# A four-layer graph network on one core: row scales carried by a product in the third node stage, edge features loaded a group ahead, setup reordered

## The chip, the cores and the metric

The kernel runs on one core of a Trainium2 chip. The time is device microseconds of one launch: the median of 3 runs was 4004.23 us (3977.79 to 4006.18). The engines are PE (matrix products), DVE (vector), ACT (scalar functions), POOL (here nearly only an issuer of DMAs) and SP (an issuer of DMAs). They have one instruction queue each and meet through semaphores.

## The reference, cut to what matters

There are 50,000 nodes and 50,000 edges sorted by destination; a row has 128 fp32 features. Four layers follow each other, each as a sum over edges and a layer norm:

```python
edge_index = jnp.stack([src, dst])
x = _layernorm(x + L0(x, edge_attr_7, node_vec1, edge_weight1, src, dst, ...))
x = _layernorm(x + L1(x, edge_index, edge_type_8, ...))
x = _layernorm(x + L2(x, node_vec1, node_vec1_n2, src, dst))
x = _layernorm(x + L3(x, edge_index, edge_attr_64, edge_weight, ...))

def L2(weight, cj, ci, src, dst):
    msgs = (weight * cj)[src]
    h = segment_sum(msgs, dst, num_segments=weight.shape[0])
    return h * ci
```

L1 sends the row x[src] through the matrix of the edge's type (8 types), averages per type and destination, and adds over types. L3 computes `ef = (relu(edge_attr @ We1 + be1) @ We2 + be2) * sigmoid(w * Wt + bt)` for each edge, which does not depend on x. The scale `ci` of L2 is `node_vec1_n2`, one number for each node.

## The kernel before, in words

Nodes and edges are cut into T = 392 tiles of 128 rows, and 98 groups of 4 tiles. The stages run one after the other, with a barrier between them:

- `constants_stage` loads the weights (21 DMAs on SP, one queue), builds the identity and masks on POOL, and makes bias rows on DVE in a chain of small dependent steps.
- `order_stage` loads the destinations twice, compares neighbours on DVE and counts the falls with one PE product. If there are none (as here), it copies six lists inside DRAM, and waits for them.
- `index_stage` works on the lists, mostly on DVE in one dependent chain (`link` makes every step wait for the one before). For each of the 8 types it counts the edges of an edge's destination by a forward and a backward scan; `is_rel` holds for each tile and type which edges have it.
- `edge_stage` 0 and 1 do the edges of the first two layers; `node_stage` 0 and 1 add their sums to x and normalise.
- `group_stage` 2 and 3 do the edges of L2 and L3, a group at a time. POOL gathers the rows (4 indirect DMAs a group, two groups of buffers). Stage 2 also computes L3's `ef` beside it, since its own work is small: SP loads a group's 64 edge features and its weights (`load_raw`, two buffers), PE multiplies them (`features`, then `features2` one step later), DVE weighs them (`weigh`), SP stores them.
- `node_stage` 2 and 3 are the node parts of L2 and L3.

A stage is written as one `step` function for each engine, and `walk_groups` calls it for each group (the middle ones in a hardware loop, four groups a turn). So an engine's order is the order of the calls in its step, with `g.back(n)` for the group n steps earlier. SP's step of group stage 2 is `load_raw(g)`, `store_features(g.back(2))`, `store(g.back(4))`; `load_raw(g)` waits on `e_h1`, which PE raises after `features`, and `store_features` on `e_ef`, which DVE raises after `weigh`. POOL's gather of group g waits on `consumed` of group g-2.

In node stage 2 a step does this. DVE's `mark` (L1725) builds `place`, a 0/1 matrix from row numbers; PE (L1687) multiplies it with the 4 tiles of edge sums into a PSUM bank `p_y` of a ring of four; DVE's `make` (L1755) computes p_y * scale + x into `y`; DVE takes statistics of `y` (L1769, L1779); ACT takes the root (L1607) and writes the normed rows (L1619); ACT stores them. SP and POOL load the sums (L1559), POOL loads x (L1575). Node stages 1 and 3 have no `make`: there PE adds x with an identity product into the bank, and statistics and norm read the bank. Node stage 3 adds twice x (L1696) and a bias term (L1697), each one product of 512 columns.

Of the kernel before, what the change touches and what calls it, by code (L numbers as in the profile page):

```python
# [166 lines left out]
def order_stage(nc, c, A, S):  # L167


    with ExitStack() as ctx:  # L170
# [6 lines left out]
        worst = sb("worst", [P, 1])  # L177
        p_flag = ctx.enter_context(nc.psum_tensor("p_flag", [P, 512], FP32))
        loaded, v, voted, ready = sems(nc, ctx, "order", "loaded", "dve", "voted", "ready")
        with nc.Block() as block:  # L180
# [6 lines left out]
            def _(dve):  # L187
                dve.wait_ge(loaded, 32)
# [8 lines left out]
            @block.tensor  # L197
            def _(pe):
                pe.wait_ge(v, 3)
                pe.matmul(p_flag[0:1, 0:1], worst[:, :], c.ones[:, 0:1], start=True, stop=True).then_inc(voted, 1)  # L200

        keys_i = sb("keys_i", [P, CHUNK], I32)
# [16 lines left out]
        with nc.Block() as block:  # L219
            @block.sync  # L220
            def _(sp):
                unsorted = sp.value_load(c.falls[0:1, 0:1], min_val=0, max_val=P)
# [29 lines left out]
                with sp.Else():  # L252
# [3 lines left out]
                    sp.wait_ge(small_in, 16 * (len(LISTS) + 1))  # L256

            @block.vector
            def _(dve):
                unsorted = dve.value_load(c.falls[0:1, 0:1], min_val=0, max_val=P)  # L260
# [37 lines left out]
                with dve.Else():  # L298
                    dve.nop()

            @block.gpsimd
            def _(pool):
                unsorted = pool.value_load(c.falls[0:1, 0:1], min_val=0, max_val=P)
# [20 lines left out]


def constants_stage(nc, c, A):

    with ExitStack() as ctx:
        loaded, zeroed, made, split, blanked, padded = sems(
            nc, ctx, "const", "loaded", "zeroed", "made", "split", "blanked", "padded")  # L330

        def sb(name, shape, dt=FP32):
            return ctx.enter_context(nc.sbuf_tensor(f"const_{name}", shape, dt))

        root = sb("root", [3, 2, D])
        bias = sb("bias", [3, 3, D])
        low = sb("low", [3, 3, D], BF16)
        part = sb("part", [3, 3, 3, D])
        rows = sb("rows", [3, 3, D])
        loads = [  # L340
            (c.w0[:, :], A["L0_gnn_W"][:, :]),
            (c.we9[0:RAW, :], A["L0_gnn_We"][:, :]),
            (c.we9[RAW:RAW + 1, :], A["L0_gnn_b"]),
            (c.we9[RAW + 1:K9, :], A["L0_gnn_be"]),
            (c.w1[:, :, :], A["L1_gnn_weight"].rearrange("r f g -> f r g")),
# [17 lines left out]
        with nc.Block() as block:  # L363
            @block.sync
            def _(sp):
                sp.wait_ge(padded, 3)
                for dst, src in loads:
                    sp.dma_start(dst, src).then_inc(loaded, 16)
# [1590 lines left out]
```

## Time and profile before

| | |
|---|---|
| runs | 3977.79, 4006.18, 4004.23 us |
| the profiled execution | 4006.47 us, its span 4004.5 us |
| setup (constants, order, index) | about 0 to 175 us |
| edge 0, node 0 | to 685, to 1065 us |
| edge 1, node 1 | to 1987, to 2276 us |
| group 2, node 2 | to 2866, to 3198 us |
| group 3, node 3 | to 3713, to 4004 us |
| mean granted TensorE clock | 0.937 |

The stage borders were read from the first and last instructions of the stages' lines. Durations of a windows row are busy time, which can lie beside the busy time of other engines; dividing by a stage's 98 groups gives the work of one group. PEclk is the granted clock: 1.00 is 2.4 GHz and 0.50 is 1.2 GHz. In names the trace leaves out digits (`we9` is `we`). The rows on which the argument rests stand in their own section below.

### The profile page before, as it was taken

The numbers are of one execution on the slowest core, as the hardware profiler recorded it, in microseconds if no ns is written. First come the engines' busy times: TensorE is split into PE (matmuls) and PEld (weight loads), VectorE is DVE, ScalarE is ACT, GpSimd is POOL, SyncE is SP. The second block draws the span as 40 slices with busy tenths as digits, with TensorE's granted clock in tenths as the row PEclk, the third lists the DMA queues.
The fourth block names the chain that finished last, engine by engine and source line by source line (L and its number), as shares of the span: only waits on it lengthen the run. The fifth ranks groups of instructions, "written<-read, shape, count | busy, mean of one in ns | idle before, by whom it ended". The sixth has DMA issues, their size and how long they took to land. (4 is left out here: it accounts for less than half of the span.)

```text
span 4004.5 us, 110493 instructions
## 1 busy us (share of the span) xinstructions
PE 3411.0 (85%) x19003; PEld 2474.7 (62%) x19155; DVE 3014.4 (75%) x12217; ACT 2063.7 (52%) x6178; POOL 1931.5 (48%) x2461
## 2 busy tenths in 40 slices
PE   1299998999799999999887788888666599999898
PEld 1288887988655555555555454455455488888554
DVE  5898987888799999999877534333599845554898
ACT  0033333777677777777665533333355522222566
POOL 0177775222344444444333466666433277776333
PEclk9999999999999999999999999999755599999999
DMA  5155555777422222222298655544588645554887
GB/s 192 27 112 110 111 110 116 213 213 212 139 58 57 57 57 57 57 57 57 73 283 267 214 162 163 158 153 153 183 239 238 207 142 157 156 157 148 250 277 249
DMA packets 506617, 604.83 MB, mean 151 GB/s; under 512 B 84996, under 2 KB 342156, under 8 KB 506208
## 3 DMA queue, kind: packets, MB, share of 16 engines
q0 software_dynamic: 94080, 233.17, 23.1%
q1 hardware_dynamic: 341894, 242.30, 20.0%
q10 hardware_dynamic: 70560, 128.48, 9.2%
q14 instruction: 59, 0.48, 0.0%
q8 instruction: 24, 0.39, 0.0%
HBM read 370.66 MB, written 248.60 MB: 155 GB/s over the span
## 5 line engine op out<-in xcount | busy, mean ns | idle before, releaser
L1219 POOL DMA_INDIRECT group_gathered<-rows,group_idx x784 | 744.0, 949 | 354.4 <-issue 216.3
L998 PE MATMUL edge_p_z<-w,edge_xT 128*128 128x512 f32 x1568 | 747.7, 599 | 0.0
L1096 DVE SCALAR_TENSOR_TENSOR edge_pick<-edge_p_z,is_rel,edge_pick 128x128 f32<-128x128 f32 x2352 | 642.4, 344 | 23.6 <-issue 13.3
L813 POOL DMA_INDIRECT edge_gathered<-rows,edge_idx x392 | 375.2, 957 | 489.3 <-PE edge_p_T L976 469.5
L1687 PE MATMUL node_p_y<-node_sumrows,node_place 128*128 128x128 f32 x2352 | 439.9, 341 | 198.6 <-DVE node_place L1725 123.1
L1687 PEld LDWEIGHTS node_p_y<-node_sumrows,node_place 128*128 128x128 f32 x2352 | 372.5, 238 | 381.1 <-issue 186.1
L1021 PEld LDWEIGHTS edge_p_sum<-edge_msg,edge_one_hot 128*128 128x128 f32 x3136 | 439.1, 191 | 194.4 <-issue 89.0
L813 POOL DMA_INDIRECT edge_gathered<-in_x_aug,edge_idx x392 | 371.8, 949 | 298.2 <-ACT edge_idx L797 194.0
L1021 PE MATMUL edge_p_sum<-edge_msg,edge_one_hot 128*128 128x132 f32 (+1 forms) x3136 | 480.2, 276 | 2.4 <-DVE edge_acc L1123 2.4
L998 PEld LDWEIGHTS edge_p_z<-w,edge_xT 128*128 128x128 f32 x1568 | 258.1, 190 | 207.0 <-DVE edge_pick L1096 174.2
L1619 ACT ACTIVATE node_out<-node_y,node_shift,node_rstd 128x128 f32<-128x128 f32 x784 | 322.6, 482 | 58.2 <-DVE node_shift L1796 56.7
L1575 POOL DMA_DIRECT2D node_x<-rows x294 | 157.8, 537 | 401.9 <-DVE node_y L1755 126.4
L1461 DVE TENSOR_SCALAR group_totals<-group_carry,joins,group_totals 128x1 f32<-128x1 f32 x196 | 53.5, 273 | 352.7 <-ACT group_totals L1313 351.0
L1619 ACT ACTIVATE node_out<-node_p_y,node_shift,node_rstd 128x128 f32<-128x128 f32 x784 | 293.8, 455 | 41.7 <-DVE node_shift L1796 38.2
L933 ACT ACTIVATE edge_pick<-edge_p_z,is_rel 128x128 f32<-128x128 f32 x784 | 244.7, 363 | 123.1 <-PE edge_p_z L998 68.8
L1725 DVE TENSOR_TENSOR node_place<-ramp,node_of 128x512 f32<-128x512 f32 x392 | 268.3, 685 | 24.2 <-PEq L87 16.9
L922 ACT ACTIVATE edge_one_hot<-edge_away,inv_cols,minus_inv 128x256 f32<-128x256 f32 x392 | 235.3, 600 | 83.8 <-ACT edge_away L918 80.9
L976 PE MATMUL edge_p_T<-ident,edge_gathered 128*128 128x128 f32 x784 | 230.0, 293 | 52.5 <-DMA edge_gathered<-in_x_aug,edge_idx 28.0
L1123 DVE SCALAR_TENSOR_TENSOR edge_acc<-edge_out,goes_on,edge_p_sum 128x132 f32<-128x132 f32 (+1 forms) x784 | 270.3, 345 | 0.3
L1607 ACT ACTIVATE node_std<-node_moments,eps 128x4 f32<-128x4 f32 x392 | 116.6, 297 | 283.9 <-ACT node_out L1619 178.2
L885 ACT COPY edge_xT<-edge_p_T 128x128 f32<-128x128 f32 x392 | 104.0, 265 | 306.0 <-PE edge_p_sum L1021 235.6
L1287 ACT ACTIVATE group_h<-group_p_e,cols 128x512 f32<-128x512 f32 x98 | 67.4, 687 | 355.0 <-PE group_p_tw L1359 355.0
(237 smaller groups left out, 7444.2 us busy)
## 6 DMA issues: line engine op xcount, KB each, us to landing
rows<-node_out ACTq DMA_DIRECT2D x294, 256.0 KB, 3.1
node_x<-rows POOLq DMA_DIRECT2D x294, 256.0 KB, 4.0
tight<-group_out SPq DMA_DIRECT2D x196, 256.0 KB
node_sumrows<-tight SPq DMA_DIRECT2D x588, 64.0 KB, 3.5
sums<-edge_out SPq DMA_DIRECT2D x392, 66.0 KB
node_x<-in_x_aug POOLq DMA_DIRECT2D x98, 264.0 KB, 3.1
sums<-edge_out SPq DMA_DIRECT2D x392, 64.0 KB
features_at<-group_ef SPq DMA_DIRECT2D x98, 256.0 KB
```

Source lines behind the costliest of these rows:

```text
L813: pool.indirect_dma_start(gathered[:, t.slot, :], None, rows_in, bass.IndirectOffsetOnAxis(ap=idx[:, t.slot:t.slot + 1], axis=0))\
L922: act.activation(one_hot[:, t.j, :], away[:, t.b, :], ACT.Relu, bias=c.inv[:, t.col()], scale=c.minus_inv[:, t.col()]).then_inc(hot, 1)
L933: ins = act.activation(pick[:, r, t.b, :], p_z[t.b][:, r, :], ACT.Copy, scale=c.is_rel[:, bass.ds(t.n, 1), r])
L976: pe.transpose(p_T[t.b], gathered[:, t.slot, 0:D], c.ident[:, :]).then_inc(turned, 1)
L998: ins = pe.matmul(p_z[t.b][:, rels, :], x, c.w1[:, rels, :], start=True, stop=True)
L1021: ins = pe.matmul(p_sum[t.slot % n_sum][:, half, :], one_hot[:, t.j, half * P:half * P + P], rows, start=True, stop=True)
L1096: dve.scalar_tensor_tensor(pick[:, r % 2, j, :], p_z[j][:, r, :], c.is_rel[:, bass.ds(t.n, 1), r], pick[:, r % 2, j, :], ALU.mult, ALU.add ...
L1123: dve.scalar_tensor_tensor(acc[:, 0:wide], out[:, t.slot, 0:wide], c.goes_on[:, t.col()], p_sum[t.slot % n_sum][:, 1, :], ALU.mult, ALU.ad ...
L1219: pool.indirect_dma_start(gathered[:, g.b, k, :], None, rows_in, bass.IndirectOffsetOnAxis(ap=idx[:, g.slot, k:k + 1], axis=0))\
L1619: ins = act.activation(out[:, s, k, :], src, ACT.Identity, bias=shift[:, s, k:k + 1], scale=rstd[:, s, k:k + 1])
L1687: ins = pe.matmul(p_y[s][:, k, :], place[:, g.b, k, :], sumrows[:, s, k, :], start=k == 0, stop=layer == 2 and k == QUAD - 1)
L1725: dve.tensor_tensor(place[:, g.b, :, :], c.ramp[:, None, 0:P].to_broadcast([P, QUAD, P]), c.node_of[:, g.tiles()][:, :, None].to_broadcast ...
```

## The change

Four things are changed.

1. Node stage 2. The scales no longer multiply on DVE after the sums. POOL loads a group's 512 scales as one row (`load_scale`, 2 KB, into one partition of a zeroed tile); PE spreads them to all partitions by a product with a matrix of ones (`spread_scale`, 512 columns, into one of two banks); `mark` then builds `place` as (ramp == node_of) * scale, four instructions in place of one; PE adds x by an identity product of 512 columns; `make` and the tile `y` are gone, and statistics and norm read the bank. POOL's load of x now waits on `summed` instead of `made`. A memset of `scale_row` on DVE precedes the stage, and POOL waits for it.
2. Group stage 2. SP loads the raw features of group g+1 in the step of group g.
3. Setup. `constants_stage` is gone; its work stands in the second block of `order_stage`, the weights ahead of the list copies on SP, DVE's chain behind the branch, so that the first block (the test of the order) runs first. `scale2_cols` is no longer loaded.
4. Index stage. The sums over types: the carry is added type by type (8 instructions of 392 columns), the two sides are added once, masked once, and folded in halves (4, 2, 1 types) instead of reduced with a stride. `is_rel` is laid out type by type, so that its writes and reads are along tiles.

```diff
 # order_stage, second block
             @block.sync
             def _(sp):
+                sp.wait_ge(padded, 3)
+                for dst, src in loads:
+                    sp.dma_start(dst, src).then_inc(const_in, 16)
                 unsorted = sp.value_load(c.falls[0:1, 0:1], min_val=0, max_val=P)
...
+                sp.wait_ge(const_in, 16 * len(loads))
...
 # DVE of that block: 8 memsets ahead of the branch, and behind it
+                dve.wait_ge(const_in, 16 * len(loads))
+                dve.reciprocal(c.inv_deg[:, :], c.inv_deg[:, :])
...
 # index_stage
-                        dve.tensor_tensor_scan(run[:, r, way], seg, masks[:, r, way], 0.0, ALU.mult, ALU.add)
+                        dve.tensor_tensor_scan(runs[side][:, r, way], seg, masks[:, r, way], 0.0, ALU.mult, ALU.add)
...
-                    link(dve.tensor_tensor(tmp[:, :, :], through[:, None, :].to_broadcast([P, REL, T]),
-                                           carryC[:, :, None].to_broadcast([P, REL, T]), ALU.mult))
-                    link(dve.tensor_tensor(tmp[:, :, :], tmp[:, :, :], run[:, :, :], ALU.add))
-                    link(dve.tensor_tensor(tmp[:, :, :], tmp[:, :, :], masks[:, :, :], ALU.mult))
-                    link(dve.tensor_reduce(total[:, side, :], tmp[:, :, :].rearrange("p r t -> p t r"), AXX, ALU.add))
-                link(dve.scalar_tensor_tensor(total[:, 0, :], total[:, 0, :], -1.0, total[:, 1, :], ALU.add, ALU.add))
+                    for r in range(REL):
+                        last = dve.scalar_tensor_tensor(runs[side][:, r, :], through[:, :], carryC[:, r:r + 1],
+                                                        runs[side][:, r, :], ALU.mult, ALU.add)
+                    link(last)
+                link(dve.tensor_tensor(run[:, :, :], run[:, :, :], back[:, :, :], ALU.add))
+                link(dve.tensor_tensor(run[:, :, :], run[:, :, :], masks[:, :, :], ALU.mult))
+                for n in (4, 2, 1):
+                    link(dve.tensor_tensor(run[:, 0:n, :], run[:, 0:n, :], run[:, n:2 * n, :], ALU.add))
+                link(dve.tensor_scalar(total[:, 0, :], run[:, 0, :], -1.0, None, ALU.add))
...
-                    ins = dve.tensor_scalar(c.is_rel[:, :, r], p_cols[0][:, :], float(r), None, ALU.is_equal)
+                    ins = dve.tensor_scalar(c.is_rel[:, r, :], p_cols[0][:, :], float(r), None, ALU.is_equal)
...
 # group_stage, SP
+                if layer == 2:
+                    load_raw(Group(0, 0, 4))
                 def step(g):
                     if layer == 2:
-                        load_raw(g)
+                        load_raw(g.back(-1))
                         store_features(g.back(2))
                     store(g.back(4))
...
 # node_stage, POOL
+                def load_scale(g):
...
+                    wait(pool, spread, g.n + 1 - NODE_RING)
+                    pool.sem_inc(passed_pool, 1)
+                    pool.dma_start(scale_row[0:1, g.slot, :, :].rearrange("a k p -> a (k p)"),
+                                   c.scale2_row[bass.ds(g.n * SPAN, SPAN)]).then_inc(scale_in[g.slot], 16)
...
 # PE
+                def spread_scale(g):
...
+                    pe.wait_ge(scale_in[g.slot], 16 * g.round + 16)
+                    wait(pe, placed, g.n - 1)
+                    pe.matmul(p_scale[g.b][:, :, :], c.ones[:, :], scale_row[:, g.slot, :, :], start=True, stop=True)\
+                        .then_inc(spread, 1)
...
+                    if layer == 2:
+                        ins = pe.matmul(p_y[s][:, :, :], c.ident[:, :], x[:, s, :, :], start=False, stop=True)
...
+                        if layer == 2:
+                            spread_scale(g.back(-1))
                         place_sums(g)
...
 # DVE, mark
+                    if layer == 2:
+                        dve.wait_ge(spread, g.n + 1)
+                        for k in range(QUAD):
+                            ins = dve.scalar_tensor_tensor(place[:, g.b, k, :], c.ramp[:, 0:P],
+                                                           c.node_of[:, bass.ds(g.n * QUAD + k, 1)],
+                                                           p_scale[g.b][:, k, :], ALU.is_equal, ALU.mult)
+                        ins.then_inc(placed, 1)
+                        return
...
 # DVE, make (now for layer 0 alone)
-                            ins = dve.scalar_tensor_tensor(y[:, s, k, :], p_y[s][:, k, :], c.scale2[:, col],
-                                                           x[:, s, k, :], ALU.mult, ALU.add)
```

On SP, at the start of group stage 2 (raw loads are `group_raw`, stores of the features `features_at`), the order was:

```order
658 L1232 DMA group_raw<-by_dst_raw 64x512
659 L1233 DMA group_raw<-by_dst_weight 1x512
660 L1232 DMA group_raw<-by_dst_raw 64x512
661 L1233 DMA group_raw<-by_dst_weight 1x512
662 L1232 DMA group_raw<-by_dst_raw 64x512
663 L1233 DMA group_raw<-by_dst_weight 1x512
664 L1240 DMA features_at<-group_ef 128x512
```

and now is:

```order
656 L1221 DMA group_raw<-by_dst_raw 64x512
657 L1222 DMA group_raw<-by_dst_weight 1x512
658 L1221 DMA group_raw<-by_dst_raw 64x512
659 L1222 DMA group_raw<-by_dst_weight 1x512
660 L1221 DMA group_raw<-by_dst_raw 64x512
661 L1222 DMA group_raw<-by_dst_weight 1x512
662 L1221 DMA group_raw<-by_dst_raw 64x512
663 L1222 DMA group_raw<-by_dst_weight 1x512
664 L1229 DMA features_at<-group_ef 128x512
```

Four loads stand ahead of the first store of features, where there were three; from there on every raw load stands one store of features and one store of rows earlier than before.

On DVE, in the first steps of node stage 2 (`node_place` is the place matrix, `node_y` the scaled rows plus x), the order was:

```order
1217 L1725 TENSOR_TENSOR node_place<-ramp,node_of 128x512 x2
1218 L1755 SCALAR_TENSOR_TENSOR node_y<-node_p_y,scale,node_x 128x128 x4
1219 L1769 BN_STATS node_stats<-node_y 128x6 x4
1220 L1779 BN_AGGR node_moments<-node_stats 128x2 x4
1221 L1725 TENSOR_TENSOR node_place<-ramp,node_of 128x512
1222 L1755 SCALAR_TENSOR_TENSOR node_y<-node_p_y,scale,node_x 128x128 x4
```

and now is:

```order
1216 L1737 MEMSET node_scale_row 128x2048
1217 L1756 SCALAR_TENSOR_TENSOR node_place<-ramp,node_of,node_p_scale 128x128 x8
1218 L1798 BN_STATS node_stats<-node_p_y 128x6 x4
1219 L1808 BN_AGGR node_moments<-node_stats 128x2 x4
1220 L1756 SCALAR_TENSOR_TENSOR node_place<-ramp,node_of,node_p_scale 128x128 x4
1221 L1798 BN_STATS node_stats<-node_p_y 128x6 x4
```

A group's one wide and four narrow instructions became four narrow ones, and nothing stands any longer between PE's product and the statistics.

On PE, the first steps of node stage 2 now read (before, a step was the four products `node_p_y<-node_sumrows,node_place` alone):

```order
854 L1684 MATMUL node_p_scale<-node_scale_row,ones 128x512 x2
855 L1706 MATMUL node_p_y<-node_sumrows,node_place 128x128 x4
856 L1714 MATMUL node_p_y<-node_x,ident 128x512
857 L1684 MATMUL node_p_scale<-node_scale_row,ones 128x512
858 L1706 MATMUL node_p_y<-node_sumrows,node_place 128x128 x4
```

The spreading product of the next group stands ahead of a group's own products.

## Rows read from the trace of the kernel before

**Rows 1.** Windows view, group stage 2 and node stage 2; the column line first.

```profile
core 0: us, PE busy (x) PEld busy (x) DVE busy (x) ACT busy (x) POOL busy (x), PEclk, DMA share, GB/s
2276.00:2866.00 590.00, 472.40 (x1934) 285.32 (x1960) 219.77 (x690) 220.26 (x491) 374.37 (x397) 0.93 0.49 154
2866.00:3198.00 332.00, 202.99 (x784) 174.70 (x784) 298.80 (x1468) 191.71 (x491) 102.30 (x192) 0.50 0.78 231
```

**Rows 2.** Windows view, steady stretches of node stages 1, 2 and 3; same columns.

```profile
2030.00:2230.00 200.00, 162.59 (x755) 101.41 (x772) 145.84 (x772) 121.90 (x352) 75.18 (x141) 0.99 0.91 276
2900.00:3150.00 250.00, 156.17 (x605) 134.66 (x605) 232.35 (x1137) 147.47 (x379) 81.18 (x152) 0.50 0.81 239
3760.00:3960.00 200.00, 197.70 (x844) 110.47 (x843) 183.20 (x848) 127.17 (x354) 75.67 (x142) 1.00 0.90 278
```

**Rows 3.** Lines view, node stage 2: busy us, mean ns | idle before, releaser.

```profile
L1687 PE MATMUL node_p_y<-node_sumrows,node_place 128*128 128x128 f32 x784 | 203.0, 440 | 131.7 <-DVE node_place L1725 116.0 <-DMA node_sumrows<-tight 15.7
...
L1755 DVE SCALAR_TENSOR_TENSOR node_y<-node_p_y,scale,node_x 128x128 f32<-128x128 f32 x392 | 109.8, 343 | 6.6 <-PE node_p_y L1687 6.6
...
L1725 DVE TENSOR_TENSOR node_place<-ramp,node_of 128x512 f32<-128x512 f32 x96 | 65.5, 683 | 0.7
```

**Rows 4.** Waits view, 2277 to 2866 us: total us, times, longest us.

```profile
PE group_p_e L1358 <- DMA group_raw<-by_dst_weight: 110.9, 55, 14.8
...
POOL group_gathered L1219 <- PE group_p_acc L1398: 95.3, 80, 3.6
```

**Rows 5.** Timeline of SP's DMA issues, 2500 to 2512 us: start, duration, what.

```profile
2501.42 0.34 SPq L1240 DMA_DIRECT2D features_at<-group_ef  x1
...
2503.59 0.51 SPq L1232 DMA_DIRECT2D group_raw<-by_dst_raw  x1
```

**Rows 6.** Timeline of POOL, first and last issues of three stages.

```profile
1986.86 0.57 POOL L1575 DMA_DIRECT2D node_x<-rows  x1 [31.43 <-POOLq L87]
...
2277.16 0.99 POOL L1219 DMA_INDIRECT group_gathered<-rows,group_idx  x1 [20.10 <-ACT group_idx L1279]
...
2841.61 0.94 POOL L1219 DMA_INDIRECT group_gathered<-rows,group_idx  x1 [0.30 <-issue]
...
2862.49 0.57 POOL L1575 DMA_DIRECT2D node_x<-rows  x1 [19.93 <-POOLq L87]
...
3200.11 0.99 POOL L1219 DMA_INDIRECT group_gathered<-rows,group_idx  x1 [21.45 <-ACT group_idx L1279]
...
3690.62 0.94 POOL L1219 DMA_INDIRECT group_gathered<-rows,group_idx  x1 [0.30 <-issue]
```

**Rows 7.** Timeline of the setup, SP and DVE, 0 to 45 us.

```profile
1.54 0.39 SPq L368 DMA_DIRECT2D w<-in_L_gnn_W  x1
...
9.74 0.43 SPq L368 DMA_DIRECT2D scale<-in_scale_cols  x1
...
12.36 2.60 DVE L398 RECIPROCAL inv_deg<-inv_deg 128x392 f32<-128x392 f32 x1 [9.47 <-DMA scale<-in_scale_cols]
...
23.36 0.81 SPq L184 DMA_DIRECT2D pair<-in_dst  x2
...
30.09 0.85 SPq L254 DMA_DIRECT2D by_dst_dst<-in_dst  x1
...
43.79 1.30 SPq L664 DMA_DIRECT2D dsti<-by_dst_dst  x3
```

**Rows 8.** Timeline of DVE in the index stage, 56 to 158 us.

```profile
56.71 0.57 DVE L529 SCALAR_TENSOR_TENSOR digits<-digits,first 128x392 f32<-128x392 f32 x1
...
86.27 2.27 DVE L558 TENSOR_SCALAR masks<-typf 128x392 f32<-128x392 f32 x8
...
99.00 3.42 DVE L581 TENSOR_TENSOR tmp<-through,carryC 128x3136 f32<-128x3136 f32 x1
...
115.16 7.03 DVE L565 TENSOR_TENSOR_SCAN run<-same,masks 128x392 f32<-128x392 f32 x8
...
151.57 5.77 DVE L609 TENSOR_SCALAR is_rel<-p_cols 128x392 f32<-128x392 f32 x8
```

**Rows 9.** Page, DMA packets of the whole run.

```profile
DMA packets 506617, 604.83 MB, mean 151 GB/s; under 512 B 84996, under 2 KB 342156, under 8 KB 506208
```

More of the change, by code:

```diff
@@ L187, in _ @@
             def _(dve):
+                dve.memset(one[:, :], 1.0)
                 dve.wait_ge(loaded, 32)
@@ new lines, in _ @@
+                dve.wait_ge(split, steps)
+                dve.wait_ge(shaped, 4)
+                dve.tensor_scalar(rows[:, :, :], thirds[:, 0, :, :], c.ident[0:3, 0:1], None, ALU.mult).then_inc(split, 1)
+                for k in (1, 2):
+                    dve.wait_ge(split, steps + k)
+                    dve.scalar_tensor_tensor(rows[:, :, :], thirds[:, k, :, :], c.ident[0:3, k:k + 1], rows[:, :, :],
+                                             ALU.mult, ALU.add).then_inc(split, 1)
+                dve.wait_ge(split, steps + 3)
@@ L301, in _ @@
+                dve.tensor_copy(c.bias3[:, :, :], rows[:, :, :])
+                dve.wait_ge(blanked, 1)
+                for j in range(3):
+                    dve.tensor_copy(c.bias_all[0:3, j, :, :], rows[:, j:j + 1, :].to_broadcast([3, QUAD, D]))
+                dve.tensor_scalar(c.twice[:, :], c.ident[:, :], 2.0, None, ALU.mult)
+                dve.memset(c.ones3[:, :], 1.0)
+                dve.memset(c.ones16[:, :], 1.0)
             @block.gpsimd
             def _(pool):
+                pool.memset(c.ident[:, :], 0.0).then_inc(zeroed, 1)
@@ L450, in index_stage @@
         run = sb("run", [P, REL, T])
-        tmp = sb("tmp", [P, REL, T])
+        back = sb("back", [P, REL, T])
+        runs = (run, back)
         through = sb("through", [P, T])
@@ L564, in _ @@
                     for r in range(REL):
-                        dve.tensor_tensor_scan(run[:, r, way], seg, masks[:, r, way], 0.0, ALU.mult, ALU.add)
+                        dve.tensor_tensor_scan(runs[side][:, r, way], seg, masks[:, r, way], 0.0, ALU.mult, ALU.add)
                     link(dve.tensor_tensor_scan(through[:, way], seg, seg, 1.0, ALU.mult, ALU.mult))
-                    dve.tensor_copy(ends[:, 0, :, None], run[:, :, end])
+                    dve.tensor_copy(ends[:, 0, :, None], runs[side][:, :, end])
                     link(dve.tensor_copy(ends[:, 1, :, None], through[:, None, end].to_broadcast([P, REL, 1])),
@@ L933, in pick_first @@
                         ins = act.activation(pick[:, r, t.b, :], p_z[t.b][:, r, :], ACT.Copy,
[L934 removed]
+                                             scale=c.is_rel[:, r, t.col()])
                     ins.then_inc(picked, 1)
@@ L1687, in place_sums @@
                             ins = pe.matmul(p_y[s][:, k, :], place[:, g.b, k, :], sumrows[:, s, k, :],
-                                            start=k == 0, stop=layer == 2 and k == QUAD - 1)
-                    if layer in (1, 3):
+                                            start=k == 0, stop=False)
+                    if layer > 0:
                         pe.wait_ge(x_in[s], x_in.base[s] + 16 * g.round + 16)
@@ L1710, in _ @@
             def _(dve):
+                if layer == 2:
+                    dve.memset(scale_row[:, :, :, :], 0.0).then_inc(blanked, 1)
                 def mark(g):
```

212 lines of the change are left out of this document (93 added, 119 removed).

## The prediction, as it was put on record before the changed kernel ran

> **What bounds the kernel now.** I read the windows view by stages first, then the waits and the lines inside the stages that the change touches, then timelines. A stage cannot overlap with the next, so each has its own bound, and a gain in a stage is worth its full size.
>
> *Node stage 2.* The windows view of the stages shows 332 us, DVE busy for 298.8 of them and the granted clock at 0.50 [rows 1]. In its steady part DVE is busy 93% (232.35 of 250), and POOL issued 152 DMAs, two a group, so 76 groups took 3.29 us each. The steady parts of node stages 1 and 3 have 141 and 142 such DMAs in 200 us: 2.84 and 2.82 us a group. These two differ in PE work (163 and 198 us busy) and DVE work (146 and 183), but not in pace, DMA share (0.91 and 0.90) or rate (276 and 278 GB/s) [rows 2]. I read from this that they are bound by their DMA traffic, which is the same 768 KB a group in node stage 2, and that node stage 2 is not (0.81, 239 GB/s): there DVE is the bound. PE's idle time, 116.0 us of it ended by `node_place`, is the same fact seen from PE [rows 3].
>
> *Group stage 2.* The waits view shows PE waiting 110.9 us in 55 waits for the raw features (the weights' load is the second of the pair), and POOL waiting 95.3 us for PE to release gathered rows [rows 4]. SP's timeline shows why: the raw load is issued 2.2 us behind the store of the features, and that store had to wait for PE's step to end [rows 5]. So PE waits for a load that PE's own last step held back. POOL's 392 gathers took from 2277.16 to 2841.61, 564.5 us; the same 392 gathers in group stage 3 took from 3200.11 to 3690.62, 490.5 us, that is 1.25 us each without a gap [rows 6].
>
> *Setup.* SP loads the constants from 1.54, the order test begins at 23.36 when DVE's chain (from 12.36) has ended, the list copies run from 30.09 to 43.79 with DVE idle [rows 7]. The index stage is one DVE chain.
>
> **The change part by part.**
>
> *Group stage 2.* The raw load moves ahead by a step. Its wait on `e_h1` is then for the features of group g-1 and met by the start of PE's step g-1, so it needs no new wait; the store of features and the store of rows queued behind it on SP have waits of their own that end later. The load gains a step of some 5 us, against waits of 110.9 / 55 = 2.0 us each. So PE's waits go. What is late next: PE's busy time is 472.4 / 98 = 4.82 us a group, part of it at the lower clock (0.93 in the mean), and POOL's floor is 4 x 1.25 = 5.0 us. POOL becomes the bound, as in group stage 3. DMA share is 0.49 [rows 1] and would be near 0.56. Gain: 564.5 - 490.5 = **74 us**. Bounds: 0 if the load is still late, 74 at most.
>
> *Node stage 2, DVE.* Removed are the wide place instruction (683 ns) and the four of `make` (343 ns each, 109.8 us in all); added are four of the same kind that read PSUM (the spread scales), which I price at the same 109.8 us [rows 3]. DVE's busy time falls by 65.5 us to about 233 in 98 groups, 2.4 us each, under the 2.84 of the DMAs. *PE.* Added are two products of 512 columns a group. Node stage 3 has just this load (four narrow, two wide) and takes 197.7 us for 71 groups, 2.8 us each at clock 1.00 [rows 2]. *ACT* reads a bank in place of `y`, as in the two sister stages. So the stage should run as its sisters do. From the first load of x to the first gather of the next stage it takes 3200.11 - 2862.49 = 337.6 us, node stage 1 took 2277.16 - 1986.86 = 290.3 us [rows 6]. Gain 47.3 us.
>
> Two costs are new. The scale row: 2 KB a group in 16 pieces. By bytes it is 0.3% of 768 KB, by packets 2.4% (16 against 768 KB / 1.19 KB = 645, with the page's mean packet, 604.83 MB / 506617) [rows 9]; over 98 x 2.84 = 278 us that is 1 to 7 us. I take 3, nearer to the bytes, since the pieces are short. POOL's third issue, 0.54 us, is hidden: POOL is busy 76 of 200 us [rows 2]. The start: a memset of 2048 columns, then the scale's landing and a product come before the first `place`, in the time in which x and the sums landed anyway (3.5 us, from the first load at 2862.49 to the stage's first product at 2866 [rows 1, 6]). If nothing of it overlapped it would be two such landings. Between 0 and 7 us; I take 3.5, one landing. Net **-41 us**, between -32 and -47.
>
> *Setup.* The order test now starts at about 1 instead of 23.36. The 6.7 us from 23.36 to 30.09 end at about 7.5. There SP issues the 20 loads (1.54 to 9.74, 8.2 us, up to about 15.7), reads the flag (under 1 us), and issues the copies, which take 43.79 - 30.09 = 13.7 us as before. The first index load goes at about 30.2. DVE's chain began 10.8 us behind the first issue and took at most the 11.0 us from 12.36 to 23.36, so it ends at about 7.5 + 21.8 = 29.3 at the latest, just under the copies [rows 7]. Gain 43.8 - 30.2 = **13.6 us**, between 8 (if loads and copies disturb each other) and 15.
>
> *Index stage.* A side's combining took 115.16 - 99.00 = 16.2 us, so 32.3 for both, and 0.6 for the instruction that joined them (of the kind at 56.71). New for a side: eight of 392 columns with two tensor inputs, between 0.57 us (one alone, 56.71) and 0.43 (an eighth of the wide one at 99.00, 3.42 us) each. I take 0.48: 3.9 us. Once: two of 3136 columns at 3.42 (6.9), folds of 1568, 784 and 392 columns at that rate (1.8, 1.0, 0.6), one of 0.4. Together 7.9 + 10.7 = 18.6. Gain **14.3 us** [rows 8]. `is_rel`: eight instructions took 5.77 us, 0.72 each, while the eight that make `masks` (both ends in SBUF, written in a row) took 2.27, 0.28 each. The new ones write in a row but still read PSUM. Bounds: 3.5 us gained, or nothing; I take 0.48 each, the pace of the two-input form, so 5.8 - 3.9 = **1.9 us** [rows 8]. The Trainium skill (VectorE: DVE Perf Modes, "The perf-mode tier table") says that an fp32 operand in PSUM keeps such an instruction at its lowest rate. By that rule the pace of `masks` is out of reach, and by the pace of `masks` the sum would be 1.6 us more.
>
> *At nothing.* Edge stage 1 reads `is_rel` as one column a time, before and after, so the wide layout costs it nothing. The lost load of `scale2` is counted above.
>
> **Sum.** 74 + 41 + 13.6 + 14.3 + 1.9 = 144.8 us. The profiled execution took 4006.47 us (span 4004.5), 2.2 above the median. 4006.5 - 144.8 = 3861.7; I forecast **3862 us**, about 3860 on the scale of the median. A measurement of this kernel tells about 1% from no change (its three runs lie 0.7% apart).
>
> **Rivals.**
>
> *A, slower: PE stays at 1.2 GHz in node stage 2.* Before, the whole stage ran at 0.50 [rows 1], where PE waited for DVE in every group [rows 3]. In the new step DVE's `mark` waits for PE's spread and PE's products wait for `mark`, so PE could again stop in each group, at the lower level. At 1.00 the load is 197.7 / 71 = 2.8 us a group [rows 2]; at 0.50 it is 5.6, or 549 us for 98 groups, about 215 more than the 337.6 of now. Total 4006.5 - 104 + 215 = 4118. It decides from the point at which PE's share at the low level lifts its 2.8 us above the DMAs' 2.84 and the start's slack, that is with a tenth of the stage or more at 1.2 GHz. Against it: node stage 1 has the level 0.99 with PE busy only 81% of its time (162.59 of 200) [rows 2], and a PE that needs 5.6 us a group never stops. 4%. The Trainium skill (TensorE: Matmul & The Clock Gate, "HAM oscillation") describes a PE that is thrown back to the low clock by a wait in each round; by that rule this case would show itself as described here, and the row at 0.50 agrees with it for the kernel before.
>
> *B: group stage 2 finds another wait.* `weigh`, the ring of two `ef` buffers or SP's in-order stores could hold PE a little in each step, and then release gathers late. Half of the gain: 3862 + 37 = 3899. For it: SP's queue still has three kinds of work. Against: the two waits of rows 4 are the ones that PE's late start explains, and the pace of the gathers in group stage 3 was held with as many kinds of work. 15%.
>
> *C: node stage 2 is bound by the loop mark, spread, products, statistics* at about 3.05 us a group in place of 2.84, so 20 us less gain: 3882. DVE's 2.4 us and PE's 2.8 must overlap well for the forecast; node stage 3 does it with similar sums. 14%.
>
> *D: the raw load is not earlier in fact*, for SP itself is late: its step would still end with a store that waits for PE's step. The group stage keeps its time: 3862 + 74 = 3936. Against: the wait is 2.0 us and the move is worth a step. 6%.
>
> **How the numbers follow.** Forecast 61%, A 4%, B 15%, C 14%, D 6%. The likeliest case has its own range: setup and index 24 to 34, node 32 to 47, group 66 to 74, and 15 us for the spread of runs, so 3835 to 3890. B and C reach to 3905. Range 3836 to 3906, with D and A left out. Faster by over 1% (under 3964): 0.95, since B, C and D are faster too; within 1%: 0.01; slower: 0.04.
>
> **What would show each step.** Group stage 2: gathers 1.25 us apart from first to last, some 491 us, and no row of PE waiting for `group_raw`; wrong if POOL still waits for `group_p_acc` by more than 20 us. Node stage 2: PEclk near 1.00, DMA share 0.90, 2.85 us a group, DVE near 230 us; A shows as PEclk 0.50 with PE near 100% busy, C as a DMA share near 0.84. Setup: first `dsti` load near 30, and edge stage 0 some 30 us earlier. Index: the first side's combining near 4 us. The prediction is wrong if the stages that nothing touches (edge 0 and 1, node 0, 1 and 3, group 3) change by more than 5 us.

## The result, and the profile of the changed kernel

The changed kernel takes 3848.32 us (median of 4 runs, 3845.15 to 3855.75), the kernel before 3998.86 us beside it (4 runs, 3977.79 to 4006.18): ratio 0.9634, 95% interval 0.9594 to 0.9675. The forecast was 3862 us, the range 3836 to 3906. The profiled execution took 3849.06 us with a span of 3847.5 us, so it is compared with 4006.47 and 4004.5.

POOL issues the first transfer of every stage, so its timeline cuts the span into stages. After, with the same stages as [rows 6]:

```profile
149.06 1.14 POOL L802 DMA_INDIRECT edge_gathered<-in_x_aug,edge_idx  x1 [141.04 <-DVE edge_one_hot L1063]
...
1957.50 0.57 POOL L1571 DMA_DIRECT2D node_x<-rows  x1 [31.87 <-POOLq L87]
...
2238.89 0.99 POOL L1208 DMA_INDIRECT group_gathered<-rows,group_idx  x1 [19.78 <-ACT group_idx L1271]
...
2729.09 0.94 POOL L1208 DMA_INDIRECT group_gathered<-rows,group_idx  x1 [0.30 <-issue]
...
2750.28 0.54 POOL L1581 DMA_DIRECT2D node_scale_row<-in_scale_row  x1 [20.25 <-DVE node_scale_row L1737]
...
3043.01 1.01 POOL L1208 DMA_INDIRECT group_gathered<-rows,group_idx  x1 [19.46 <-ACT group_idx L1271]
```

Cut in this way for both kernels (us; a stage goes from its first POOL issue to the next stage's):

| stage | before | after | difference | forecast |
|---|---|---|---|---|
| setup and index stage | 177.7 | 149.1 | -28.6 | -29.8 |
| edge stage 0, node stage 0 | 894.9 | 895.4 | +0.6 | 0 |
| edge stage 1 | 914.3 | 913.0 | -1.3 | 0 |
| node stage 1 | 290.3 | 281.4 | **-8.9** | 0 |
| group stage 2 | 585.3 | 511.4 | -73.9 | -74 |
| node stage 2 | 337.6 | 292.7 | -44.9 | -41 |
| group stage 3, node stage 3 | 804.4 | 804.5 | +0.1 | 0 |
| span | 4004.5 | 3847.5 | -157.0 | -144.8 |

Of the 12.2 us beyond the forecast, 8.9 lie in a stage that nothing touches and 3.9 in node stage 2. By the medians the gain is 150.5 us, against 144.8 forecast.

The windows view of after, for group stage 2, node stage 2, its steady part, and the steady part of node stage 1 (columns as in [rows 1]):

```profile
2240.00:2748.00 508.00, 451.79 (x1960) 276.51 (x1960) 215.21 (x684) 220.17 (x488) 370.99 (x391) 0.99 0.57 178
2752.00:3040.00 288.00, 270.06 (x1176) 158.65 (x1176) 241.79 (x1372) 176.46 (x491) 154.90 (x292) 0.97 0.86 268
2790.00:2990.00 200.00, 193.68 (x853) 113.29 (x852) 175.25 (x996) 127.11 (x356) 112.05 (x212) 1.00 0.90 280
1990.00:2190.00 200.00, 167.43 (x812) 104.02 (x811) 151.54 (x804) 126.53 (x368) 78.40 (x147) 0.99 0.95 289
```

In node stage 2 POOL now issues three transfers a group, so x212 is 70.7 groups in 200 us, 2.83 us each, against 3.29 in [rows 2]. The granted clock went from 0.50 to 1.00, PE is busy 97% of the steady part and the DMA share is 0.90. Three resources are high there at once; the experiments show what that means.

In group stage 2 the raw wait is left once, 14.8 us at the stage's start (the longest of its 55 waits in [rows 4] is this one too), and POOL has no gap beyond the 0.3 us behind each gather. The waits view of that stage (compare [rows 4]), then POOL's timeline in its middle:

```profile
POOL group_gathered L1208 <- issue: 78.3, 257, 0.3
...
PE group_p_acc L1390 <- DMA group_gathered<-rows,group_idx: 42.0, 56, 2.2
POOL group_gathered L1208 <- PE group_p_acc L1390: 40.8, 134, 0.3
```

```profile
2502.17 0.94 POOL L1208 DMA_INDIRECT group_gathered<-rows,group_idx  x1 [0.31 <-PE group_p_acc L1390]
2503.42 0.94 POOL L1208 DMA_INDIRECT group_gathered<-rows,group_idx  x1 [0.30 <-issue]
```

PE now waits for gathered rows, and the gathers are 1.25 us apart: 490.2 us from the first to the last (2238.89 to 2729.09). The prediction called itself wrong if POOL waited for `group_p_acc` by more than 20 us, and that row reads 40.8. But its 134 waits are 0.3 us each, which is also the gap behind a gather that waits for nothing (257 of 0.3 us), and the pace is the 1.25 us of group stage 3. So PE holds up no gather, and the line was drawn on a total where it should have been drawn on a wait's length (up to 3.6 us in [rows 4]).

### The profile page after: what moved, and what is told of

Read it like the earlier page. It is cut to its first block and busy times, and to the rows that moved or that the text cites. A ratio compares the mean times of both kernels' runs of the same rounds, so it can differ in the third digit from the quotient of the medians.

```text
span 3847.5 us, 111771 instructions
## 1 busy us (share of the span) xinstructions
PE 3463.5 (90%) x19546; PEld 2455.6 (64%) x19547; DVE 2942.1 (76%) x12134; ACT 2053.8 (53%) x6178; POOL 1978.0 (51%) x2559
## 2 busy tenths in 40 slices
DMA packets 509611, 604.86 MB, mean 157 GB/s; under 512 B 88116, under 2 KB 345148, under 8 KB 509200
## 3 DMA queue, kind: packets, MB, share of 16 engines
q1 hardware_dynamic: 341750, 242.10, 20.8%
## 5 line engine op out<-in xcount | busy, mean ns | idle before, releaser
L1629 ACT ACTIVATE node_out<-node_p_y,node_shift,node_rstd 128x128 f32<-128x128 f32 x1176 | 442.0, 456 | 51.9 <-DVE node_shift L1825 45.0
L1706 PEld LDWEIGHTS node_p_y<-node_sumrows,node_place 128*128 128x128 f32 x2352 | 298.4, 193 | 267.7 <-issue 111.3
L1706 PE MATMUL node_p_y<-node_sumrows,node_place 128*128 128x128 f32 x2352 | 338.8, 286 | 62.3 <-DMA node_sumrows<-sums 29.9
L1798 DVE BATCH_NORM_STATS2 node_stats<-node_p_y 128x6 f32<-128x128 f32 x1176 | 260.6, 283 | 69.1 <-PE node_p_y L1712 47.8
L1105 DVE TENSOR_TENSOR edge_out<-edge_acc,edge_p_sum 128x132 f32<-128x132 f32 (+1 forms) x784 | 222.4, 284 | 11.0 <-PE edge_p_sum L1010 7.3
L1305 ACT COPY group_totals<-group_p_acc 128x512 f32<-128x512 f32 x196 | 114.9, 586 | 189.7 <-PE group_p_acc L1393 189.7
```

The source lines that it names most:

```text
L1629: ins = act.activation(out[:, s, k, :], src, ACT.Identity, bias=shift[:, s, k:k + 1], scale=rstd[:, s, k:k + 1])
L1706: ins = pe.matmul(p_y[s][:, k, :], place[:, g.b, k, :], sumrows[:, s, k, :], start=k == 0, stop=False)
L1798: ins = dve.bn_stats(stats[:, s, k, :], src)
```

## The experiments

### Each part undone alone

**The raw load back in its own step.**

```diff
-                        load_raw(g.back(-1))
+                        load_raw(g)
```

> The changed kernel with one edit: group stage 2 loads the raw features in their own step again. Theory (the raw load was late by 2.0 us a group, and behind it POOL's gathers set the pace): group stage 2 goes from 511.4 back to about 585 us, PE waits for group_raw 55 times or so for about 110 us, POOL waits for group_p_acc about 95 us, no other stage moves: 3848 + 74 = 3922 us. Rival (the shorter stage came from what the earlier index and setup leave behind, or from chance): under 10 us. For node stage 1, which lost 8.9 us with no edit to it: if that is a property of executions and not of the change, it can read anything between 281 and 290 us here; if the earlier raw load of the next stage did it, it reads 290.

3918.42 us (median of 4), 70.1 above after. Group stage 2 went from 511.4 to 575.0 us and no other stage moved by more than 2.0. The waits view of the whole stage in this kernel:

```profile
PE group_p_e L1347 <- DMA group_raw<-by_dst_weight: 105.5, 70, 14.8
...
POOL group_gathered L1208 <- PE group_p_acc L1387: 83.4, 82, 3.6
```

Both waits of [rows 4] are back with this edit alone. The stage is 10 us shorter than in the kernel before, though its text is the same. In the kernel before with a spare product in node stage 2 (below), it took 594.6 us, again with the same text. With the late load the stage's length differs between executions by up to 20 us, with the early load it read 507.9 to 512.7 in ten profiles. Why it varies with the late load was not tried.

**The node stage of before in the changed kernel** (four `make` instructions, no spread, no identity product):

> The changed kernel with the node stage of the kernel before: four per-group instructions that make the scaled rows of x, a wide place instruction, no spread scale, no identity product. Theory (DVE bound the stage, now the DMA traffic does): node stage 2 goes from 292.7 back to about 337 us, DVE about 300 us busy, DMA share 0.81, granted clock 0.50: 3848 + 45 = 3893 us. Rival (part of the 44.9 us is the same unexplained drift that node stage 1 shows with 8.9): only some 36 us.

3899.00 us, 50.7 above after. Its windows view for node stage 2 and the steady part:

```profile
2749.00:3080.00 331.00, 202.33 (x784) 173.89 (x784) 298.84 (x1468) 191.74 (x491) 102.43 (x192) 0.51 0.77 231
2790.00:3040.00 250.00, 156.02 (x606) 134.59 (x606) 232.17 (x1136) 147.52 (x380) 80.95 (x152) 0.50 0.80 239
```

The stage took 337.95 us (337.6 before), so the 45 us are the edit's and no drift. Node stage 3, with no edit, took 298.2 us in this execution, against 292.4 in after.

**The constants ahead of the order test again.**

> The changed kernel with the constants loaded and prepared ahead of the order test again. Theory (the list copies now run beside DVE's preparation chain): the first index load goes back from 29.99 to about 43.8, the setup up to the first gather from 149.1 to about 162.9, +13.8 us in the time. Rival (DVE's chain and the copies slow each other when they overlap): less than 13, since the copies alone would be faster than 13.5 us.

3863.77 us (2 runs), 15.5 above after; the first gather moved from 149.06 to 161.95, 12.9 us. That is less than the 13.8 expected, as the rival had it, but not for the rival's reason: the copies did not get faster when DVE's chain ran elsewhere. They took 14.0 us here (first copy at 29.58, first index load at 43.58) and 13.5 in the changed kernel, and the first index load moved by 13.6.

**The index sums combined as before** (three instructions of 3136 columns and a strided reduction for each side):

> The changed kernel with the combining of the index sums of the kernel before (three instructions of 3136 columns and a reduction for each side); the wide is_rel is kept. Theory (one DVE chain, each instruction counts in full): setup plus index up to the first gather goes from 149.1 to about 162.3 us, +13.2 (15.1 measured less the 1.9 of is_rel), and nothing else moves. Rival (part of the chain is hidden behind transfers): clearly under 13.

3866.37 us (2 runs), 18.1 above after; the first gather at 164.19. Of these 15.1 us, 2.2 are the list copies, which landed later in this execution (first index load at 32.23 in place of 29.99), so the index work itself is 12.9 us. The four undone parts sum to 70.1 + 50.7 + 15.5 + 18.1 = 154.4 us, against 150.5 us for the whole. The layout of `is_rel` (1.9 us) was undone in none of them. So they add up to within a few us, which is what the medians of repeated runs differ by, as is to be expected of stages that don't overlap.

### What bounds group stage 2 now

```diff
-                    for k in range(QUAD):
+                    for k in range(QUAD - 1 if layer == 2 else QUAD):
```

> The changed kernel, but group stage 2 gathers three of the four tiles of a group and its fourth product reads the third's rows again; the fourth gather is what is left out. Theory (POOL's gathers at 1.25 us set the pace of 5.0 us a group there): POOL's floor falls to 3.75 us and the stage falls to PE's own pace, 451.79 us of work for the stage or about 4.6 us a group at most: 511.4 to 430-460 us, and PE then waits for little. Rival (another wait or PE itself sets the 5.0 us): the stage stays within 10 us of 511. Everything else as it was, node stage 1 included if its length does not depend on this.

The stage fell from 511.4 to 445.2 us (whole kernel 3786.75, one run). Its windows row:

```profile
2241.00:2686.00 445.00, 427.75 (x1960) 268.45 (x1960) 217.90 (x687) 220.06 (x488) 279.40 (x294) 0.98 0.58 189
```

With 294 gathers in place of 392 PE is busy 96% (427.75 of 445): POOL was the bound, and PE is next, 66 us below it.

### What bounds node stage 2

**The kernel before with a spare product** of 256 columns a group, to see whether the clock had a part:

```diff
+                    if layer == 2:
+                        pe.matmul(spare[:, 0:2 * P], c.ident[:, :], c.ramp[:, :], start=True, stop=True)
```

> The kernel before with a spare product of 256 columns a group in node stage 2, whose result nobody reads. It asks whether the granted clock of 0.50 had a part in that stage's 337.6 us. Theory (DVE, busy 93% of the steady part, was the bound and PE waited): the stage stays at 337 us within 4, whatever level the clock takes, since PE's extra 0.1 to 0.2 us a group fits into its waits. Rival (PE at 1.2 GHz held the stage in part): if the level rises to near 1.00 the stage shortens by over 10 us; if the level stays it lengthens by some 10 to 20 us (98 spare products on the path).

```profile
2862.00:3190.00 328.00, 182.24 (x980) 137.72 (x980) 298.66 (x1468) 190.10 (x487) 102.80 (x192) 0.89 0.77 232
```

The granted clock rose from 0.50 [rows 1] to 0.89, with 196 more product instructions PE was busy 20.8 us less, and the stage took 337.2 us, as before (337.6). The low clock cost the kernel before nothing; DVE, busy 298.8 us before and 298.7 here, was the bound. The run says something of the clock too. The waits views of PE from 2900 to 3150 us, of the kernel before and of this one:

```profile
PE node_p_y L1687 <- DVE node_place L1725: 93.8, 76, 1.8
```

```profile
PE node_p_y L1689 <- DVE node_place L1729: 110.9, 76, 2.3
```

PE waits for DVE in each of the 76 groups in both, and longer here (1.46 us a wait, against 1.23), with the granted clock at 0.90 in this stretch, against 0.50. So a wait in every group did not by itself hold PE at the low level.

**Four kernels that take a load off the changed stage.** The scale left out, the x loads left out, the product of x left out, and the last two together. Each is one execution. The cuts show the edits for the x loads and for the product:

```diff
-                    load_rows(g)
+                    if layer != 2 or (isinstance(g.i, int) and g.i == 0 and g.k < NODE_RING):
+                        load_rows(g)
```

```diff
-                        ins = pe.matmul(p_y[s][:, :, :], c.ident[:, :], x[:, s, :, :], start=False, stop=True)
```

> The changed kernel, but node stage 2 leaves the scale out: no scale rows are loaded, no spreading product, and the place matrix is made by one wide instruction from SBUF as in its sister stages; the identity product of x stays. It prices the spreading. Theory (the scale costs its start, a memset and a landing, and next to nothing in the steady part, where the DMA traffic rules): 292.7 falls by 3 to 6 us, nearly all of it before the first product, and the pace stays at 2.8 us a group. Rival (the scale rows' packets or the extra product cost in each group): 2.83 falls to 2.75 or less and the stage by 10 us or more.

> The changed kernel, but node stage 2 loads the rows of x for its first four groups alone and uses those again afterwards; the other loads, a third of the stage's bytes, are left out. Theory (the stage is bound by its DMA traffic at 2.83 us a group, 0.90 share): it goes faster, down to what PE needs, some 2.6 to 2.7 us a group, 292.7 to about 275 us, with the DMA share near 0.65. Rival (the loop of mark, spread, products and statistics, or PE's 2.8 us itself, sets the pace): unchanged within 4 us at 2.8 us a group.

> The changed kernel, but node stage 2 does not add x: the identity product is left out, all loads stay. Theory (DMA traffic bound): unchanged, 2.83 us a group and 290 to 293 us, with PE's busy time down by some 50 us in the stage. Rival (PE, busy 193.7 of 200 us in the steady part, is the bound or an equal one): 2.83 falls to about 2.6, the stage to about 272 us.

> The changed kernel, but node stage 2 neither loads x after its first four groups nor adds it: the x traffic and the identity product are left out together. Each alone took 8 to 9 us off the stage (283.7 without the loads, with PE busy 99%; 284.8 without the product, at a DMA share of 0.93). Theory (DMA traffic and PE are two nearly equal bounds, and the loop of mark, spread, products and statistics lies well below both): with both relieved it goes much faster, to DVE's 2.4 us a group, 245 to 262 us. Rival (the loop bounds it just below, at about 2.7): no more than 3 us below 283.

The windows view of the steady 200 us: first after as it is in a second execution, then without the scale, without the x loads, without the product, and without both:

```profile
2798.00:2998.00 200.00, 192.75 (x853) 113.64 (x852) 175.81 (x996) 126.47 (x355) 112.68 (x213) 1.00 0.89 281
```

```profile
2793.00:2993.00 200.00, 153.44 (x743) 91.80 (x743) 154.96 (x811) 127.20 (x372) 79.15 (x148) 1.00 0.94 290
```

```profile
2790.00:2990.00 200.00, 198.55 (x882) 117.20 (x881) 179.72 (x1031) 131.13 (x369) 77.43 (x147) 1.00 0.61 193
```

```profile
2792.00:2992.00 200.00, 148.99 (x722) 93.81 (x720) 178.17 (x1021) 129.43 (x364) 113.98 (x215) 1.00 0.93 285
```

```profile
2797.00:2997.00 200.00, 147.89 (x735) 87.37 (x734) 180.16 (x1033) 130.83 (x369) 77.42 (x147) 1.00 0.62 192
```

The pace of a group is read from DVE's timeline, where one reciprocal starts in each group: from the 11th to the 91st it is 80 groups (in after from 2790.89 to 3017.03 us, without the scale from 2790.82 to 3009.04).

| node stage 2 | us a group | stage | DMA share | PE busy of 200 | DVE busy of 200 |
|---|---|---|---|---|---|
| after (two executions) | 2.83, 2.82 | 292.7, 291.8 | 0.90, 0.89 | 194, 193 | 175, 176 |
| no scale | 2.73 | 281.4 | 0.94 | 153 | 155 |
| no x loads | 2.72 | 283.7 | 0.61 | 199 | 180 |
| no product of x | 2.77 | 284.8 | 0.93 | 149 | 178 |
| neither loads nor product | 2.72 | 280.7 | 0.62 | 148 | 180 |

The stage as it is reads 290.6 to 293.3 us in seven profiles, so 8 us are clear of the noise. Each removal brings 8 to 11 us and no more, and the two together bring 12. With neither loads nor product, PE and the transfers have room, and something else holds the pace. PE's waits view of that kernel names DVE:

```profile
PE node_p_y L1707 <- DVE node_place L1755: 64.3, 94, 1.3
```

PE waits for `place` in nearly every group. If this were a loop (the prediction's rival C: mark, spread, products, statistics), DVE would wait for PE in turn. It does not. This is all that DVE waits for from 2797 to 2997 us:

```profile
DVE node_rstd L1816 <- issue: 5.2, 18, 0.3
DVE node_moments L1807 <- ACT node_std L1618: 4.1, 24, 0.2
DVE node_moments L1807 <- DVE node_stats L1797: 2.2, 13, 0.2
```

No wait is for PE or for a transfer, and none is longer than 0.3 us. So DVE itself is the bound, as in the kernel before, and PE's wait is that fact seen from PE. Its floor is 2.72 us a group: 2.45 of busy time (180.16 us in 73.5 groups) and 0.27 between its own instructions. In the kernel before the same gaps were 0.23 a group (250 - 232.35 us over 76 groups, [rows 2]).

This also says what holds the other kernels. Without the x loads the pace is the same 2.72 us, and there too DVE waits for neither PE nor a transfer. PE is busy 199 of 200 us there, but with 51 us less of PE work (neither loads nor product) the pace did not change, so PE did not hold it; at most it lay level with DVE. Without the product PE waits 17.0 us for the scale's row and 6.0 for the sums, and DVE waits 2.4 us for PE: there the pace lies between DVE's floor and the transfers. Without the scale DVE has less to do and waits for PE, and PE waits for the sums, at a DMA share of 0.94; the waits of DVE and PE from 2793 to 2993 us:

```profile
DVE node_stats L1778 <- PE node_p_y L1709: 24.1, 42, 1.7
```

```profile
PE node_p_y L1701 <- DMA node_sumrows<-tight: 27.7, 38, 1.6
```

PE also waits 17.2 us for ACT there, so that the transfers are the bound of that kernel is likely and not shown. So DVE's floor, PE's work (2.7 us a group) and, as it seems, the transfers lie within 4% below the stage's 2.83 us. A kernel that relieves DVE alone was not tried. My expectations for the x loads (275 us), the product (unchanged) and both (245 to 262) all missed, for each took one bound as alone and DVE's floor as its busy time.

The price of the scale, 292.7 - 281.4 = 11.3 us, was expected at 3 to 6. The pace gives most of it, 98 x 0.10 = 9.7 us, so the rival was right: it costs in each group. The start adds little: the first reciprocal comes 14.2 us behind the stage's first issue, and 13.4 without the scale. Which of its transfer, its product and its longer `mark` costs the most was not separated. The transfer is more than the prediction took it for: the whole run has 509611 DMA packets, and 506473 without the scale, which is 32 packets a group.

### Node stage 1, which nothing touches

No experiment was made for it, but each profile holds it. It took 290.3 us in the profiled execution of the kernel before, and in the 13 others 276.3 to 285.8 us: 277.9 in the kernel before with the spare product (same text up to there), 281.4 and 285.8 in two executions of the changed kernel. The windows view of that stage in the spare-product kernel:

```profile
1990.00:2190.00 200.00, 170.99 (x821) 106.03 (x822) 150.93 (x804) 123.33 (x357) 79.87 (x151) 0.99 0.95 290
```

151 issues are 75.5 groups, 2.65 us each, at a DMA share of 0.95, against 2.84 us and 0.91 in [rows 2]. So the 8.9 us are a difference between executions, and the profile shown of before had the slowest. Why the transfers go faster in one execution than in another is open.

### Could the setup give more?

The five loads that DVE's chain reads first, then the list copies, then the other fifteen:

```diff
+        first = loads[10:14] + loads[19:20]
+        rest = loads[0:10] + loads[14:19]
```

> The changed kernel with the setup's loads split: the five that DVE's preparation chain reads (the bias rows and inv_deg) go first, then the list copies, then the other fifteen, which DVE no longer waits for. Theory (the stretch up to the first index load is SP's 20 loads, 6.95 to 15.1 us, then 13.5 us of copies): first index load at 22 to 24 us in place of 30 to 32, everything after it earlier by that much, 8 us off the time (0.2%). Rival (copies and loads share the DMA queues, so the copies land later by what the loads moved behind them cost): first index load at 28 to 30, gain of 2 us or less.

> The changed kernel itself once more, to stand beside the split setup on the same chip and to see how much a stage's length changes from one execution to the next. Theory for node stage 1 (it varies between executions, and the kernel before was profiled in a long one): between 276 and 284 us here. Every stage that has no DMA landings in its path repeats within 1 us.

3854.14 us (5 runs, ratio 0.9624, interval 0.9603 to 0.9646) beside 3856.72 us for the changed kernel on the same chip (5 runs, 0.9633, 0.9610 to 0.9655): no difference that can be told. SP's timeline of the split setup, first copy and first index load:

```profile
10.00 0.90 SPq L291 DMA_DIRECT2D by_dst_dst<-in_dst  x1
...
28.07 1.30 SPq L660 DMA_DIRECT2D dsti<-by_dst_dst  x3
```

The copies began 6.5 us earlier (after: 16.51) but took 18.1 us, where after they took 13.5 (16.51 to 29.99), and 13.5 to 15.7 in the ten profiles with this setup. With fifteen loads issued behind them 4.6 of the 6.5 us were given back: the rival's case, in one profile. In the repeated kernel node stage 1 read 285.8 us, 2 above the upper end that I had set, and group stage 2 512.5.

## Why the prediction was right, and where its steps were not

- **Group stage 2, -74: -73.9 measured.** The raw load goes a step ahead, PE's wait is gone but for the one at the stage's start, POOL becomes the bound at 1.25 us a gather, as the sister stage showed. Rivals B and D did not occur; POOL's 40.8 us of waits for `group_p_acc`, over the 20 us that the prediction allowed, are gaps of 0.3 us. The undone edit and the three-gather kernel both confirm the mechanism. The size agrees so closely by luck: with the late load the same stage reads 575 to 595 us. The prediction's 2.0 us a wait counts the one at the start (14.8 us) with the others, which were 1.8 us each.
- **Node stage 2, -41: -44.9 measured.** The bound before was rightly named as DVE: undone, the stage is back at 337.95; with the clock raised it stays at 337.2. The four instructions that read the spread scales took 109.7 us, priced at 109.8. DVE's busy time was 241.8 us, not 233: the times of its lines fell by 64.6 us, near the 65.5 taken, but instructions overlap their neighbours, and the engine's busy time fell by 57. Three steps failed, and the first two partly cancelled. First, I read the two sister stages as bound by one thing, their transfers, because their paces agreed (2.84 and 2.82). They agreed by chance: node stage 1 was in a slow execution, and in the other profiles it was 4 to 14 us shorter than the 290.3 that I took as anchor; node stage 3 has PE busy 197.7 of 200 [rows 2] and no wait of PE for a transfer in that stretch, so its transfers do not hold it, and it reads 292.0 to 298.2. Second, the scale was priced at 3 for its packets plus 3.5 for the start, with nothing for its product and its longer `mark`; it cost 11.3, some 9.7 of them in the pace, on a stage that takes 281.4 without it. It was counted as 16 packets a group and is 32. Third, DVE's floor was taken as its busy time, 2.4 us a group, "under the 2.84 of the DMAs"; it is 2.72, since the busy time is 2.45 and the gaps between its own instructions, 0.23 a group in the kernel before already, were left out. Rival C, which I gave 14%, did not occur: no loop through PE was seen, and the floor of 2.72 is DVE's own.
- **Rival A, the clock.** The granted clock is 1.00 in the steady part; it did not occur. In the kernel before the low level cost nothing, as the spare product shows; what it would cost with the two added products was not tried. The rival's condition, a PE that stops in each group, is not enough for the low level: with the spare product PE stopped for longer in each group, at 0.90.
- **Setup, -13.6: -13.8 measured** (first index load from 43.79 to 29.99); undone, 12.9. DVE's chain ended at 27.7, under the copies, as bounded by 29.3. In the nine other profiles of this setup the first index load went at 30.3 to 32.2.
- **Index stage, -14.3, with `is_rel` -16.2: -15.2 measured on DVE's chain, -14.8 from the first index load to the first gather.** The timeline of DVE:

```profile
85.47 4.39 DVE L568 SCALAR_TENSOR_TENSOR run<-through,carryC,run 128x392 f32<-128x392 f32 x8
...
104.85 3.43 DVE L571 TENSOR_TENSOR run<-run,back 128x3136 f32<-128x3136 f32 x1
...
124.69 3.86 DVE L598 TENSOR_SCALAR is_rel<-p_cols 128x392 f32<-128x392 f32 x8
```

  The eight instructions of 392 columns take 0.55 us each, not the 0.48 that I chose between 0.43 and 0.57: +1.0 us over both sides, which is the whole miss on the chain. A row of a single instruction (0.57, [rows 8]) was the better guide than an eighth of a wide one. `is_rel` fell from 5.77 to 3.86, the -1.9 forecast, 0.48 each where `masks` from SBUF take 0.28. The Trainium skill (VectorE: DVE Perf Modes, "The perf-mode tier table") says that an fp32 operand in PSUM keeps such an instruction at the lowest rate, and this trace agrees.
- **"Wrong if an untouched stage changes by more than 5 us".** Node stage 1 did, by 8.9, so by my own line this part was wrong. The line was set below what executions differ by in that stage (276 to 290 us), and I had one execution to read. Of the 12.2 us that the span lies below the sum, 8.9 are this.

## What to carry to other kernels

Two stages that run at the same pace are not shown to have the same bound: look for the resource that is full in each, and do not take a DMA share of 0.90 for full when another stage reaches 0.95. An engine's floor is its busy time plus the gaps between its own instructions; read these gaps in a stage that it bounds. To tell a loop between two engines from a bound by one, look whether the waits go both ways. When one bound is removed, count what lies within a few per cent below it; here three did, and taking away a third of the traffic brought 3% of the stage. A load that is issued behind a store which waits for the consumer's own step is late by construction, and moving it ahead by a step was worth nearly half of the whole gain (73.9 of 157.0 us).

## What the runs showed of the hardware that I had not expected

- 256 more product columns a group lifted the granted clock of a PE that had been at 0.50 for a whole stage to 0.89, and lowered PE's busy time from 203.0 to 182.2 us; the time of the stage did not change. PE waited for DVE in every group in both, 1.23 and 1.46 us each.
- DVE, with nothing to wait for, still leaves 0.23 to 0.27 us a group between its own instructions in this stage.
- The same node stage 1 takes 276 to 290 us from one execution to the next, at DMA shares of 0.91 to 0.96, while group stage 3, where POOL's gathers set the pace, reads 511.5 to 513.0 in all profiles.
- Fifteen small constant loads that were put behind the list copies went with copies of 18.1 us in one profile, against 13.5 to 15.7 in ten without.
